# Keeping the scratch of q and k in three row blocks and loading a group by two transfers

### What is the reference?

```python
def layer(x):
    x = x + layernorm(attention(layernorm(x)))
    x = x + layernorm(ffn(layernorm(x)))

def attention(x):
    q, k, v = split(x @ w_qkv.T + b_qkv)      # 32 heads of q, 8 of k, 8 of v
    q, k = rope(q), rope(k)
    k, v = repeat(k, 4), repeat(v, 4)
    scores = q @ k.T / sqrt(32), causal
    return softmax(scores) @ v @ w_o.T + b_o

def ffn(x):
    gates = softmax of the two largest of x @ gate_w.T (8 experts)
    return x @ base_w.T + base_b + 2 * sum over experts of gate * (x @ lora_A.T @ lora_B.T)
```

### Which lines change?

The scratch of q and of k gets a third block of rows. The high half of a pair is stored twice, with the same source and two places, and the low half once, so that the 96 rows of a group stand in the scratch in the order in which the tile wants them. A group is then loaded by one transfer for q_t and one for k_t, each of 96 partitions. The semaphore counts follow: three stores for a pair (48 in place of 32) and two loads for a group (32 in place of 64). The bytes that are loaded stay the same.

```diff
--- before.py
+++ after.py
@@ -128,8 +128,8 @@
 
 
 def build(nc, x, x_t, w_qkv, b_qk, b_v, w_out, b_o, w_ffn, b_ffn, cos_t, sin_t, ident_h, row_mask_h, before_h, out):
-    q_scratch = nc.dram_tensor("q_scratch", [BATCH, PAIRS - 1, 2, 2, P, SEQ], F32).ap()
-    k_scratch = nc.dram_tensor("k_scratch", [BATCH, 2, 2, P, SEQ], F32).ap()
+    q_scratch = nc.dram_tensor("q_scratch", [BATCH, PAIRS - 1, 3, 2, P, SEQ], F32).ap()
+    k_scratch = nc.dram_tensor("k_scratch", [BATCH, 3, 2, P, SEQ], F32).ap()
     v_scratch = nc.dram_tensor("v_scratch", [NT, P, VD], F32).ap()
     att_scratch = nc.dram_tensor("att_scratch", [BATCH, KV, P, SEQ], F32).ap()
     den_scratch = nc.dram_tensor("den_scratch", [BATCH, KV, REP, SEQ], F32).ap()
@@ -395,7 +395,7 @@
         def pairs_stored(eng, last):
 
             for j in range(2):
-                eng.wait_ge(qk_stored[j], 32 * ((last - j) // 2 + 1))
+                eng.wait_ge(qk_stored[j], 48 * ((last - j) // 2 + 1))
 
         def primed_after(p, i, c):
 
@@ -477,11 +477,13 @@
 
                 k = PAIRS * b + p
                 j = k % 2
-                dst = q_scratch[b, p] if p < PAIRS - 1 else k_scratch[b]
+                dst, again, low = (q_scratch[b, p], 2, 1) if p < PAIRS - 1 else (k_scratch[b], 1, 2)
                 sp.wait_ge(rope_hi, 2 * k + 2)
-                sp.dma_start(dst[0].rearrange("r p t -> p r t"), turn_h[j][:].bitcast(F32)).then_inc(qk_stored[j], 16)
+                for i in (0, again):
+                    sp.dma_start(dst[i].rearrange("r p t -> p r t"), turn_h[j][:].bitcast(F32)
+                                 ).then_inc(qk_stored[j], 16)
                 sp.wait_ge(rope_lo, 2 * k + 2)
-                sp.dma_start(dst[1].rearrange("r p t -> p r t"), turn[j][:, :, 1, :]).then_inc(qk_stored[j], 16)
+                sp.dma_start(dst[low].rearrange("r p t -> p r t"), turn[j][:, :, 1, :]).then_inc(qk_stored[j], 16)
 
             def store_v(t):
                 sp.wait_ge(evac, evacs(USES * (t // TT) + PAIRS) + t % TT + 1)
@@ -504,10 +506,8 @@
                 k = k_scratch[b].rearrange("l r (d h) t -> (l r d) (h t)", d=HD // 2)[:, SEQ * g:SEQ * g + SEQ]
                 q_dst = q_t[s][:].rearrange("p h t -> p (h t)").bitcast(F32)
                 k_dst = k_t[s][:].bitcast(F32)
-                sp.dma_start(q_dst[0:2 * HD, :], q[:, cols]).then_inc(qk_loaded[s], 16)
-                sp.dma_start(q_dst[2 * HD:KROWS, :], q[0:HD, cols]).then_inc(qk_loaded[s], 16)
-                sp.dma_start(k_dst[0:HD, :], k[0:HD, :]).then_inc(qk_loaded[s], 16)
-                sp.dma_start(k_dst[HD:KROWS, :], k[:, :]).then_inc(qk_loaded[s], 16)
+                sp.dma_start(q_dst[0:KROWS, :], q[:, cols]).then_inc(qk_loaded[s], 16)
+                sp.dma_start(k_dst[0:KROWS, :], k).then_inc(qk_loaded[s], 16)
 
             def load_v(b):
 
@@ -843,7 +843,7 @@
             def rope_to_hi(b, p):
                 k = PAIRS * b + p
                 if k >= 2:
-                    act.wait_ge(qk_stored[k % 2], 32 * (k // 2))
+                    act.wait_ge(qk_stored[k % 2], 48 * (k // 2))
                 for i in range(2):
                     act.wait_ge(rope_sum, 2 * k + i + 1)
                     nc.scalar.copy(turn_h[k % 2][:, i, :], turn[k % 2][:, i, 0, :]).then_inc(rope_hi, 1)
@@ -1086,7 +1086,7 @@
                 k, u = PAIRS * b + p, USES * b + p
                 r = turn[k % 2]
                 if i == 0 and k >= 2:
-                    dve.wait_ge(qk_stored[k % 2], 32 * (k // 2))
+                    dve.wait_ge(qk_stored[k % 2], 48 * (k // 2))
                 half = bank[2 + 2 * (u % 3) + i]
                 bias = bias_qk[:, 2 * p + i:2 * p + i + 1]
                 dve.wait_ge(proj_ps, 2 * u + i + 1)
@@ -1530,7 +1530,7 @@
 
                 s = n % SLOTS
                 if i == 0:
-                    pe.wait_ge(qk_loaded[s], 64 * (n // SLOTS + 1))
+                    pe.wait_ge(qk_loaded[s], 32 * (n // SLOTS + 1))
                     if n == 0:
                         pe.wait_ge(xt_ready, TT)
                         pe.wait_ge(pack_copied, BATCH - 1)
```

### Where does the old version spend its time?

The page is one execution under the profiler, slowest core; times in us unless marked ns, Lnnn a source line. Parts: engine busy times, 40 slices in busy tenths (PEclk is TensorE's granted clock), DMA queues, the critical chain, the costliest instruction groups (busy, mean ns, idle before and its releaser), DMA issues.

```text
span 1005.7 us, 17229 instructions
## 1 busy us (share of the span) xinstructions
PE 984.4 (98%) x6315; PEld 801.4 (80%) x6315; DVE 715.8 (71%) x1967; ACT 386.9 (38%) x661; POOL 473.2 (47%) x477
## 2 busy tenths in 40 slices
PE   6999999999999999999999999999999999999997
PEld 5888898888886666665666679999999999999996
DVE  7787584865568898988989777666666666666655
ACT  7221121110137777777777672222222222222221
POOL 1455564634448999999998921111111111111110
PEclk9999999999999999999999999999999999999999
DMA  9643545346248876665556473222222232222201
GB/s 352 237 173 130 194 149 181 124 146 189 85 153 213 197 201 178 170 164 144 140 137 148 132 228 90 87 84 84 84 84 84 84 85 83 79 79 79 60 22 42
DMA packets 80851, 135.09 MB, mean 134 GB/s; under 512 B 8040, under 2 KB 47232, under 8 KB 77696
## 3 DMA queue, kind: packets, MB, share of 16 engines
q1 hardware_dynamic: 80768, 134.00, 45.1%
HBM read 93.07 MB, written 40.38 MB: 133 GB/s over the span
## 4 chain that ended last, share of the span: by engine, by line
PE 87%; DVE 6%; DMA 3%; issue 1%; POOL 1%; ACT 1%; SPq 1%; POOLq 0%; DVEq 0%
PE bank L1460 20%; PE bank L1462 19%; PE bank L1461 19%; PE bank L1542 8%; PE bank L1564 7%; PE bank L1580 7%; PE bank L1601 2%; PE bank L1740 1%; PE bank L1607 1%; DMA q_t<-shift_l 1%; DVE bank L1117 1%; DVE ln_st L1044 1%; DVE xt_raw L1155 1%; DMA x_first<-x 1%; PE bank L1550 1%
## 5 line engine op out<-in xcount | busy, mean ns | idle before, releaser
L1117 DVE CUSTOM_DVE_ANT_0 bank<-bank,row_mask 128x384 f32<-128x384 f32 (+3 forms) x512 | 235.0, 522 | 56.9 <-PE bank L1542 56.6
L712 POOL TENSOR_TENSOR ln_rs<-ln_ve,minus_half 128x1 f32<-128x1 f32 x52 | 53.2, 1023 | 346.1 <-DVE ln_mm L1053 346.1
L918 ACT ACTIVATE prob<-bank 128x512 f32<-128x512 f32 x320 | 173.4, 599 | 33.5 <-PE bank L1564 27.1
L1462 PE MATMUL bank<-wf_l,xt_h 128*128 128x384 f32 (+3 forms) x384 | 130.2, 339 | 0.0
L1460 PE MATMUL bank<-wf_h,xt_h 128*128 128x384 f32 (+3 forms) x384 | 129.8, 338 | 0.2 <-DVE z L1309 0.2
L1461 PE MATMUL bank<-wf_h,xt_l 128*128 128x384 f32 (+3 forms) x384 | 129.6, 338 | 0.0
L1542 PE MATMUL bank<-k_t,q_t 96*128 96x384 f32 (+3 forms) x512 | 117.9, 328 | 2.4 <-DMA k_t<-k_scratch 2.4
L1460 PE MATMUL bank<-xt_h,wq_h 128*128 128x512 f32 x304 | 119.6, 394 | 0.0
L1461 PE MATMUL bank<-xt_h,wq_l 128*128 128x512 f32 x304 | 119.1, 392 | 0.0
L1462 PE MATMUL bank<-xt_l,wq_h 128*128 128x512 f32 x304 | 118.9, 391 | 0.0
L781 POOL TENSOR_TENSOR key_sum<-key_sum,prob 128x512 f32<-128x512 f32 x92 | 116.4, 1293 | 0.0
(11 more groups left out here) (128 smaller groups left out, 1932.0 us busy)
## 6 DMA issues: line engine op xcount, KB each, us to landing
q_t<-q_scratch SPq DMA_DIRECT2D x32, 512.0 KB, 5.2
q_scratch<-turn_h SPq DMA_DIRECT2D x16, 512.0 KB, 2.8
q_scratch<-turn SPq DMA_DIRECT2D x16, 512.0 KB, 3.2
q_t<-q_scratch SPq DMA_DIRECT2D x32, 256.0 KB, 5.5
att_scratch<-att SPq DMA_DIRECT2D x32, 256.0 KB, 3.1
at_raw<-att_scratch SPq DMA_DIRECT2D x16, 512.0 KB, 4.1
x<-x SPq DMA_DIRECT2D x16, 512.0 KB, 4.2
out<-z SPq DMA_DIRECT2D x15, 512.0 KB, 2.9
```

The source lines that it names most:

```text
L712: nc.gpsimd.tensor_tensor(ln_rs[j][:], ln_ve[j][:], minus_half[:], ALU.pow).then_inc(count, 1)
L918: nc.scalar.activation(prob[n % 2][:, i, :, :].rearrange("p h q -> p (h q)"), score_bank(n, i)[:], ACT.Exp, scale=INV_SQRT_HD).then_inc(pr ...
L1117: last = nc.vector.tensor_tensor_reduce(out=row, in0=row, in1=row_mask[:, SEQ - w:SEQ], scale=1.0, scalar=LOWEST, op0=ALU.add, op1=ALU.max ...
L1462: return mm(dst, a_h, w_l, start=False, stop=stop, skip_group_check=True)
```

### What were the times without the change?

| | |
|---|---|
| time, median of 3 runs | 1009.5 us (1007.81 to 1009.93) |
| the profiled execution | 1007.73 us, its span 1005.7 us |
| TensorE (PE) busy | 984.4 us, 98% |
| VectorE (DVE) busy | 715.8 us, 71% |
| ScalarE (ACT) busy | 386.9 us, 38% |
| GpSimd (POOL) busy | 473.2 us, 47% |
| moved by DMA | 135.09 MB, mean 134 GB/s |
| HBM read, written | 93.07 MB, 40.38 MB |

### What was predicted before the run?

The prediction took TensorE to bound the kernel where the change acts, with a 2.4 us wait for the first k_t. It summed 1009.5 - 0.5 (wait) - 0.3 (clock dip) = 1008.7 us, range 1005.8 to 1011.2.

### Did it help?

About level: a run takes 0.26% less time than it did.

The changed kernel takes 1006.3 us (median of 20 runs, 1003.9 to 1008.6) against 1008.6 us before (20 runs, 1006.7 to 1009.9). The ratio is 0.9974, with an interval of 0.9968 to 0.9981: it is faster by 0.26%, 2.6 us by the ratio and 2.3 us by the medians.

What follows compares the result with a forecast made beforehand.

Steps and rivals of the forecast that it cites:

- The wait for the first k_t gets shorter by half of the issue time saved, 0.5 us.: At group 0's loads: k issued 1.1 us earlier, only half counted because the same bytes pass full DMA engines; 0.5 us gained.
- The clock's dip behind that wait (a granted clock of 0.57 for 4 us) gets a little shorter, 0.3 us.: Behind TensorE's wait for the first k_t: a shorter wait may shorten the 4 us at clock 0.57, say 0.3 us.
- way to a larger gain: At the first k_t: the wait falls under what drops the clock, 1.7 us plus 1.1 us, giving 1006.7 us.
- The later groups' loads are issued far ahead, so the issue time saved there is not on the path.: Groups after group 0: SyncE gains 1.1 us each, but no TensorE wait names these loads, so nothing is counted.
- The 20 further stores cost nothing, since the second copy goes out while SyncE waits for the low half.: Between waits for rope_hi and rope_lo: 10.5 MB more stores, each landing in 2.8 us within a 3.8 us gap, mostly hidden.
- The way to a slower kernel: Ahead of the first loads: doubled stores delay them by one store's 2.8 us, ending at about 1012 us; slower given 0.16.
- The likeliest band: Whole kernel's time within 0.2% of before, given 0.62; faster by over 0.2% had 0.22, slower 0.16.

### Why it came out faster, and what the prediction missed

The change makes the kernel faster by 0.26% (interval 0.19% to 0.32%), because each group's bytes, loaded by two transfers in place of four, are done earlier, at two places where TensorE waits for a transfer. The loads leave SyncE in 0.9 us in place of 2.1, and where the DMA engines are full with them they move 248 to 265 GB/s in place of 220 to 230. Both places were measured alone: with two loads for the first four groups only the kernel took 0.9983 of the time before (0.9972 to 0.9994), with two loads for the other 28 only 0.9990 (0.9981 to 0.9999); the whole change took 0.9974. With the stores of the change and four loads it took 1.0005 (0.9994 to 1.0016).

*The wait for the first k_t gets shorter by half of the issue time saved, 0.5 us.* Right in its size. The last k transfer of the group was issued 1.24 us closer behind the first q transfer but flew 0.74 us longer, with the DMA engines at a busy share of 1.02 and 1.03 in both kernels; from first issue to landing it was 6.77 us in place of 7.27. The prediction took the engines' rate to be the same, and it was not: in the 12 us from 3 us behind the first issue on, it was 230 GB/s before and 261 after. Over all profiles the wait was 2.1 to 2.9 us with four transfers for group 0 (four kernels) and 1.4 to 2.1 with two (three kernels).

*The clock's dip behind that wait (a granted clock of 0.57 for 4 us) gets a little shorter, 0.3 us.* The size stood for the wrong shape. The dip does not shrink; it is there or not: after a wait of 1.8 us it still took as much clock, 0.72 and 0.85 in two stretches of 4 us. The stretch from the first row score to the first score took 61.9 to 62.0 us in the six profiles that have the dip and 60.4 in the two that don't, so it costs 1.5 us or nothing. Behind first waits of 1.8 to 2.9 us it was there, and in one kernel with two loads for the first groups, after a wait of 1.4 us, it was not. With the load of row_mask, 256 KB, moved behind group 0 in the changed kernel, the wait was 0.8 us, the granted clock 1.00 behind it, and the kernel 0.26% faster than the changed one. The profile of the changed kernel has the dip, but the mean granted clock of its executions says that not all have: it was 0.998 or more in 8 of 20, and in none of 50 of the kernel before. Over all kernels with four transfers for the first groups that is none of 85 executions, with two it is 17 of 44, and with the load of row_mask moved as well 5 of 5. The eight executions took 1.8 us less than the other twelve of the changed kernel on the average, so about 0.7 of the 2.6 us are made there. That a high mean stands for a missing dip is read off the eight profiles; the stretch itself is on record for these alone. The prediction had this as its way to a larger gain, 1006.7 us.

While the dip lasts, matmuls of 512 columns start 0.43 us apart in the kernel before and else 0.23, with a granted clock of 0.57 from 227 to 231 us and 1.00 behind it, so the clock stands at the lower of its levels of 1.2 and 2.4 GHz. TensorE's rows of the kernel before, in the dip and behind it:

```profile
227.61 0.63 PE L1461 MATMUL bank<-xt_h,wq_l 128*128 128x512 f32 x1
228.04 0.63 PE L1462 MATMUL bank<-xt_l,wq_h 128*128 128x512 f32 x1
...
231.59 0.39 PE L1462 MATMUL bank<-xt_l,wq_h 128*128 128x512 f32 x1
231.82 0.39 PE L1460 MATMUL bank<-xt_h,wq_h 128*128 128x512 f32 x1
```

The Trainium skill, "TensorE: Matmul & The Clock Gate", Part 1, gives two states, 1.2 GHz for an idle and 2.4 GHz for a busy engine; the spacings of 0.43 and 0.23 us, with none held between them, agree.

*The later groups' loads are issued far ahead, so the issue time saved there is not on the path.* This step failed, and it was worth about 1.0 us (0.1 to 1.9), as the kernel with two loads for the 28 later groups only shows. The loads themselves are early, as the prediction said. But behind them in the queue stand two rows of 8 KB for the next group, issued just in time, and TensorE waits for those. In the kernel before four steps of the loop (from one copy of a group's result to the next) were longer than the usual 9.13 us by 0.10 to 0.71 us, each behind another load of 512 KB or more next to a group's (two further steps behind such a pair stayed at 9.13 and 9.14); in the changed kernel none was, and the small rows landed in a median of 2.4 us and not 2.9. TensorE's waits in the profile of the kernel before named this wait, at 0.7 us, but the prediction only looked for waits for the scratch. They named less than half of it: the loop lost 1.5 us there. In two other profiles with the same four transfers in the loop it lost 1.0 and 0.5 us, so the loss varies between executions or kernels; why is not shown. That bytes queued ahead are what delays the rows was seen when the load of v was moved in the kernel before: the losses left their groups and came up at two of the three places where v then stood, 3.4 us in the profiled execution where v met another load of 512 KB, and the kernel was 0.24% slower (0.10% to 0.39%).

The Trainium skill, "DMA: Bandwidth & Descriptors", "Queues, rings and completion order", says that on each DMA engine descriptors are consumed in ring order. The traces agree with that: an 8 KB transfer takes 1.8 us at best and 4.84 us behind 1472 KB.

*The 20 further stores cost nothing, since the second copy goes out while SyncE waits for the low half.* Right in the outcome. The high halves of k were issued 3.8 us ahead of the low half again (210.12 and 213.94), the low half of k landed in 2.8 us as before, and with two stores for a pair and merged loads (of rows that are not the group's) the kernel took 0.9975 of the time before, no less than with three stores. For q the reason held less well: its low halves landed in a median of 4.7 us and not 3.2, and VectorE's wait for one of them grew from 4.5 to 6.0 us, but no wait of TensorE by name grew with it. The way to a slower kernel, by 2.8 us of a store ahead of the first loads, did not come about.

*1008.7 us, range 1005.8 to 1011.2, within 0.2% at 0.62.* The time of 1006.3 us lies in the range and the direction is right, but the gain is three times the 0.8 us of the sum, and the forecast of 1008.7 is the median of the kernel before (1008.6): three runs had put that kernel at 1009.5. The likeliest band missed: the gain of 0.26% is beyond 0.2%. The range held in part by luck, since it was wide enough for a dip that stays away, and the loop's share was in no term.

Open is what lets two transfers move more bytes than four through engines that are as busy, and how much of the loop's share comes from that and how much from the issue time: no run separated the two. Open is also what decides in one execution of the changed kernel whether the clock falls.

### What carries over to other kernels?

Where small transfers are issued just in time, look at what stands ahead of them in the same queue: a large prefetch that nobody waits for can delay a row that somebody does. Measure a steady loop by the steps between one event of each turn; the odd long step shows more than the waits by name. Around a single wait of one to two microseconds on TensorE, count the clock behind it as a second price that is paid whole or not at all, and use the mean granted clock of all executions to see how often, as one profile shows one case.

### What did the runs show of the hardware?

One transfer of 96 partitions takes SyncE no longer to issue, within 0.01 us, than one of fewer partitions of the same rows: in the group loaded at 443 us, 0.43 us for q (rows of 8 KB) against 0.49 for 64 partitions and 0.58 for 32, and 0.42 us for k (rows of 2 KB) against 0.41 for 32 and 0.51 for 64. The merging saved 1.2 us (0.90 in place of 2.13 from the first issue to the end of the last).

Busy DMA engines can move more or fewer bytes in the same time. At a busy share of 1.01 to 1.04 over 12 us, the loads of the first four groups moved at 220 to 230 GB/s as four transfers for a group (four kernels) and at 248 to 265 as two (four kernels), for the same q and k tiles.

After a stretch of dense matmuls the clock stood behind waits of 0.8 and 1.4 us at the first row scores (granted clock 1.00) and fell behind 1.8 to 2.9 us there and 1.5 us in the loop (0.60); whether length alone decides is not shown. At the start of the kernel TensorE ran at its slower spacing for different times in executions of the same instructions, which moved all that followed: the first rotation began between 36.3 and 38.0 us. In two of the eight profiles the granted clock shows a fall there (0.50 from 15 to 18 us); in the changed kernel's it reads 1.00 while matmuls of 256 columns start 0.21 us apart, so the column does not show every slow stretch.
